# A field's lookups in four runs instead of seven phases, and the last eight gathered chunks added at the end

### What does this kernel compute?

```python
dense_out = jnp.maximum(dense_x @ w1 + b1, 0.0) @ w2 + b2
emb = jax.vmap(lambda t, idx: t[idx], in_axes=(0, 1), out_axes=1)(tables, sparse_x)
interaction = jnp.concatenate([emb.reshape(emb.shape[0], -1), dense_out], axis=1)
logits = jnp.maximum(interaction @ tw1 + tb1, 0.0) @ tw2 + tb2
return jax.nn.sigmoid(logits)
```

### Which lines change?

A field's seven phases are grouped into four runs, [0], [1, 2], [3, 4] and [5, 6]. At the start of a run TensorE does all projections of the next run in a row, then the chunks that wait, then all lookups of the run. There is one more buffer of turned tables (3 instead of 2) and of parts (4 instead of 3); the room comes from arrays laid over `picked_sum`. The picks of a field move to the start of the next field's first run, and keys, last columns and sums to runs as well. Chunks are scheduled by run; the last eight are held to the end, one before the picked values are added, the others behind, and the first three quarters of the columns go through the head before the last chunks are in.

```diff
@@ -73,10 +75,9 @@
     HALF = P // HALVES
     BANKS_HALF = BANKS // HALVES
     ORDER = [half * BANKS_HALF + k for k in range(BANKS_HALF) for half in range(HALVES)]
-    LEAD = 2
-    PART_SLOTS = LEAD + 1
+    PART_SLOTS = 4
     SLOTS = 3
-    TURNED_TABLES = 2
+    TURNED_TABLES = 3
     STEEP = 1024.0
     SPACE = 16
     KEY, NONE, HH, E1, DIGITS = 0, 1, 2, 3, 4
...
@@ -85,24 +86,32 @@
 
 
 
-    DENSE_PHASE = 3
-    SIDE_CLOSED = PHASES - 2
-    FIRST_PHASE, PHASE, LAST_PHASE, ADD, ISSUED, GATHER, LANDS = 13.0, 4.95, 1.8, 0.43, 5.0, 1.276, 4.5
-    chunks_of_phase, taken, time = [], 0, FIRST_PHASE
-    for m in range(PHASES):
-        s, i = divmod(m, FIELD_PHASES)
+    FIELD_RUNS = [[0], [1, 2], [3, 4], [5, 6]]
+    RUNS = [[s * FIELD_PHASES + i for i in run] for s in range(LOOKED_UP) for run in FIELD_RUNS]
+    BEGIN, MIDDLE, KEYS, END = range(len(FIELD_RUNS))
+    assert PAIRED == 6 and max(len(run) for run in RUNS) <= TURNED_TABLES
+
+
+
+    DENSE_RUN = 2
+    SIDE_CLOSED = len(RUNS) - 1
+    FIRST_RUN, RUN_TIMES, ADD, ISSUED, GATHER, LANDS = 16.0, (5.5, 9.15, 8.9, 5.2), 0.43, 5.2, 1.285, 4.5
+    FEW, MANY = (0, 1, 2, 1), (1, 3, 3, 0)
+    chunks_of_run, taken, time = [], 0, FIRST_RUN
+    for r in range(len(RUNS)):
+        s, i = divmod(r, len(FIELD_RUNS))
         here = []
-        while taken < len(CHUNKS) and DENSE_PHASE + 3 < m < SIDE_CLOSED and 0 < i < PAIRED and                 len(here) < (2 if s == LOOKED_UP - 1 else 1):
+        while taken < len(CHUNKS) and DENSE_RUN + 2 < r < SIDE_CLOSED and \
+                len(here) < (MANY if s == LOOKED_UP - 1 else FEW)[i]:
             tg, pair = CHUNKS[taken]
             last_gather = (tg * T4 + T4 - 1) * GATHERED + PAIRS[pair][-1] + 1
             if time < ISSUED + GATHER * last_gather + LANDS:
                 break
             here.append(taken)
             taken += 1
-        chunks_of_phase.append(here)
-        time += (PHASE if i < PAIRED else LAST_PHASE) + ADD * len(here)
+        chunks_of_run.append(here)
+        time += RUN_TIMES[i] + ADD * len(here)
     HELD = range(taken, len(CHUNKS))
-    HELD_TURNED = [HELD[0:2], HELD[2:TURNED]]
 
 
     def step_of(whole):
...
@@ -227,7 +236,7 @@
         projected_ps = [pb(f"projected_ps{k}") for k in range(2)]
         held_ps = projected_ps[(PHASES - 2) % 2]
         logits_ps = [dense_ps, looked_ps[0]]
-        END_COLS = [slice(0, BANK // 2), slice(BANK // 2, BANK)]
+        END_COLS = [slice(0, LAST_TG * P), slice(LAST_TG * P, BANK)]
 
         sparse_loaded = sem("sparse_loaded")
         first_loaded = sem("first_loaded")
...
@@ -479,37 +484,39 @@
                 columns_of(0, slice(q * BANK, (q + 1) * BANK), first_columns if n < BANKS - 1 else onehot_ready)
                 if n == 1:
                     high(0)
-            make_onehot(1)
-            high(1)
-            for m in range(PHASES):
-
-                s, i = divmod(m, FIELD_PHASES)
-                first = s * WHOLE + PAIR * (i + 1)
-                made = [first + k for k in range(PAIR)] if i < PAIRED and first < LOOKED_UP * WHOLE else []
-                if made:
-                    make_onehot(made[0])
-                if m + LEAD < PHASES:
-                    high(m + LEAD)
-                for w in made[1:]:
-                    make_onehot(w)
-                if m in STORE_PHASES:
-                    k = STORE_PHASES.index(m)
+            for w in range(1, SLOTS):
+                make_onehot(w)
+            for r, run in enumerate(RUNS):
+
+                made = [w + SLOTS for m in run if m % FIELD_PHASES < PAIRED for w in range(pairs(m) * PAIR - PAIR, pairs(m) * PAIR)
+                        if w + SLOTS < LOOKED_UP * WHOLE]
+                nexts = RUNS[r + 1] if r + 1 < len(RUNS) else []
+                for k in range(max(len(made), len(nexts))):
+                    if k < len(made):
+                        make_onehot(made[k])
+                    if k < len(nexts):
+                        high(nexts[k])
+                    if r == ROWS_RUN and k == 1:
+                        act.wait_ge(digits_stored[0], DMA)
+                        load_digits(act, 1, 0, row_bc[:, :, :].bitcast(f16), rows_loaded)
+                if r in STORE_RUNS:
+                    k = STORE_RUNS.index(r)
                     act.wait_ge(digits_turned, k + 1)
                     act.dma_start(digits_dram.rearrange("s k (p j) -> p s k j", p=P)[:, :, k, :],
                                   digitsT[:, k, :].rearrange("p (s j) -> p s j", j=SUB)).then_inc(digits_stored[k], DMA)
-                if m == ROWS_PHASE:
-                    act.wait_ge(digits_stored[0], DMA)
-                    load_digits(act, 1, 0, row_bc[:, :, :].bitcast(f16), rows_loaded)
-                if m == DENSE_PHASE + 2:
+                if r == DENSE_RUN + 1:
                     act.wait_ge(bottom_in_psum, 1)
                     act.activation(bottomT[:, :], dense_ps[0:QS * H_BOT, :], ACT.Relu, bias=b1_sb[:, 0:1])\
                        .then_inc(bottom_ready, 1)
-                if m == SIDE_CLOSED + 1:
+                if r == SIDE_CLOSED:
                     act.wait_ge(second_closed, 1)
                     act.activation(second_side[:, :], hidden_ps[UNITS:SIDES * UNITS, :], ACT.Copy).then_inc(second_taken, 1)
 
             def active_units(n):
-                act.wait_ge(sides_summed, n + 1)
+                if n == 0:
+                    act.wait_ge(sides_summed, 1)
+                else:
+                    act.wait_ge(held_summed, 2)
                 act.activation(active[:, END_COLS[n]], both_sides[:, END_COLS[n]], ACT.Relu).then_inc(active_ready, 1)
 
             def results(n):
...
@@ -519,12 +526,13 @@
                                logits_ps[n][0:QS, :].rearrange("p (g t j) -> p g t j", t=T4, g=TGS)[:, tgs, :, :],
                                ACT.Sigmoid, bias=tb2_sb[:, 0:1]).then_inc(result_ready, 1)
 
-            act.wait_ge(chunk_added, len(CHUNKS))
-            act.activation(held_second[:, :], held_ps[UNITS:SIDES * UNITS, 0:P], ACT.Copy).then_inc(held_taken, 1)
             act.wait_ge(head_weights, fill(HEAD_WEIGHTS))
             active_units(0)
+            results(0)
+            act.wait_ge(chunk_added, len(CHUNKS))
+            act.wait_ge(sides_summed, 2)
+            act.activation(held_second[:, :], held_ps[UNITS:SIDES * UNITS, 0:P], ACT.Copy).then_inc(held_taken, 1)
             active_units(1)
-            results(0)
             results(1)
 
         @block.vector
...
@@ -745,73 +753,79 @@
             turn_table(1)
             index_rows(slice(1, TILES), TILES - 1,
                        sparse_sb[:, :].rearrange("p (t f) -> p t f", f=F)[:, 1:TILES, 0:GATHERED])
-            lookup_digits(1, LOOKED_UP)
-            take(1)
-            difference(1)
             turn_table(2)
-            low(1)
-
-            for m in range(PHASES):
-                s, i = divmod(m, FIELD_PHASES)
-                if m + LEAD + 1 < PHASES:
-                    turn_table(m + LEAD + 1)
-                if m + LEAD < PHASES:
-                    take(m + LEAD)
-                if m + LEAD < PHASES:
-                    difference(m + LEAD)
-                if i == PAIRED and s < LOOKED_UP - 1:
+
+            for r, run in enumerate(RUNS):
+                s, i = divmod(r, len(FIELD_RUNS))
+                nexts = RUNS[r + 1] if r + 1 < len(RUNS) else []
+                turned = RUNS[r + 2] if r + 2 < len(RUNS) else []
+                if i == BEGIN and s:
                     for n in range(BANKS):
-                        pick(s, n)
-                if m == 0:
+                        pick(s - 1, n)
+                for m in nexts if r else nexts[0:1]:
+                    take(m)
+                for k in range(max(len(nexts), len(turned))):
+                    if r == 0 and k == 1:
+                        turn_table(turned[k])
+                        low(nexts[0])
+                        take(nexts[1])
+                        difference(nexts[1])
+                        continue
+                    if k < len(turned):
+                        turn_table(turned[k])
+                    if k < len(nexts):
+                        difference(nexts[k])
+                    if k > 0 and k - 1 < len(nexts):
+                        low(nexts[k - 1])
+                if r == 0:
+                    lookup_digits(1, LOOKED_UP)
                     turn_digits(0)
+                if r == 1:
                     whole_h()
-                if m == 1:
                     other_digits()
-                if m == 2:
                     end_digits()
                     turn_digits(1)
-                if m == 3:
+                if r == DENSE_RUN:
                     other_constants()
-                if m == DENSE_PHASE:
                     dve.wait_ge(dense_weights, fill(DENSE_WEIGHTS))
                     dve.tensor_copy(w2T_all[:, :, :], w2T[:, :].rearrange("p (o h) -> p o h", o=1)
```

(100 more changed lines are left out.)

### Where does the old version spend its time?

The page is one execution under the profiler, slowest core; times in us unless marked ns, Lnnn a source line. Parts: engine busy times, 40 slices in busy tenths (PEclk is TensorE's granted clock), DMA queues, the critical chain, the costliest instruction groups (busy, mean ns, idle before and its releaser), DMA issues.

```text
span 359.9 us, 5317 instructions
## 1 busy us (share of the span) xinstructions
PE 345.7 (96%) x1865; PEld 233.8 (65%) x1865; DVE 249.2 (69%) x494; ACT 264.8 (74%) x216; POOL 255.6 (71%) x270
## 2 busy tenths in 40 slices
PE   7759998999999999999999999999999999999996
PEld 3427755776677677756766776676677677757762
DVE  8866648546975796496769757846975796487623
ACT  3647956897789488859866884997798588859812
POOL 7777777777777777777777777777777777777200
PEclk9878998999999999999999999999999999999998
DMA  8897889659637933983496389449636943323100
GB/s 211 154 328 214 146 151 309 201 80 330 169 26 157 336 85 27 283 272 26 101 344 138 25 193 317 75 69 299 210 25 128 352 101 55 26 26 27 14 0 1
DMA packets 67255, 54.26 MB, mean 151 GB/s; under 512 B 19994, under 2 KB 63130, under 8 KB 67230
## 3 DMA queue, kind: packets, MB, share of 16 engines
q1 hardware_dynamic: 54860, 44.81, 39.3%
q0 software_dynamic: 8192, 8.40, 21.8%
q10 hardware_dynamic: 4178, 0.72, 1.1%
HBM read 53.74 MB, written 0.17 MB: 150 GB/s over the span
## 4 chain that ended last, share of the span: by engine, by line
PE 90%; SPq 4%; DMA 2%; ACT 1%; issue 1%; DVE 1%; ACTq 0%
PE looked_ps L876 64%; PE projected_ps L857 16%; PE hidden_ps L909 4%; DMA table_end<-in_L_rec_tables 2%; SPq L318 2%; PE looked_ps L888 2%; PE projected_ps L851 2%; PE hidden_ps L947 1%; SPq L365 1%; PE projected_ps L898 1%; ACT onehot L450 1%; PE hidden_ps L940 0%; DVE tableT L668 0%; SPq L331 0%; PE hidden_ps L930 0%
## 5 line engine op out<-in xcount | busy, mean ns | idle before, releaser
L422 POOL DMA_INDIRECT emb<-in_L_rec_tables,row_index x256 | 252.3, 986 | 78.9 <-issue 77.1
L450 ACT ACTIVATE onehot<-key,bias 128x2048 fp32r<-128x2048 int16 (+1 forms) x123 | 235.7, 1955 | 28.0 <-PE looked_ps L876 23.5
L876 PE MATMUL looked_ps<-onehot,parts 128*128 128x512 f32 x960 | 244.4, 406 | 2.6 <-DVE parts L695 2.3
L876 PEld LDWEIGHTS looked_ps<-onehot,parts 128*128 128x128 f32 x960 | 176.7, 191 | 63.9 <-issue 18.3
L668 DVE STREAM_TRANSPOSE tableT<-table 128x1024 f32<-128x1024 f32 x60 | 74.2, 1237 | 3.6 <-DMA table_end<-in_L_rec_tables 3.4
L857 PE MATMUL projected_ps<-tableT,w_bd 128*64 128x256 f32 x480 | 66.8, 400 | 5.2 <-DVE tableT L668 5.2
L674 DVE STREAM_TRANSPOSE own<-projected_ps 128x256 f32<-128x256 f32 x60 | 25.9, 432 | 57.0 <-PE projected_ps L857 56.5
L471 ACT ACTIVATE parts<-diff 128x256 fp32r<-128x256 f32 x60 | 24.6, 410 | 46.7 <-DVE diff L682 46.6
L857 PEld LDWEIGHTS projected_ps<-tableT,w_bd 128*64 128x64 f32 x480 | 29.7, 138 | 36.9 <-issue 23.0
L695 DVE TENSOR_TENSOR parts<-diff,parts 128x256 fp32r<-128x256 f32 x60 | 24.7, 412 | 9.8 <-ACT parts L471 9.7
L706 DVE SCALAR_TENSOR_TENSOR picked<-h_bc,part_f,looked_ps 128x512 f32<-128x512 f16 x36 | 24.5, 741 | 5.3 <-PE looked_ps L888 5.2
(11 more groups left out here) (106 smaller groups left out, 70.7 us busy)
## 6 DMA issues: line engine op xcount, KB each, us to landing
table<-in_L_rec_tables SPq DMA_DIRECT2D x9, 3072.0 KB
h_bc<-digits_dram SPq DMA_DIRECT2D x10, 512.0 KB, 4.6
emb<-in_L_rec_tables,row_index POOLq DMA_INDIRECT x256, 3.9
row_bc<-digits_dram SPq DMA_DIRECT2D x8, 512.0 KB
e_bc<-digits_dram SPq DMA_DIRECT2D x20, 128.0 KB, 5.4
table<-in_L_rec_tables SPq DMA_DIRECT2D x1, 1536.0 KB
table<-in_L_rec_tables SPq DMA_DIRECT2D x1, 1024.0 KB, 8.1
table<-in_L_rec_tables SPq DMA_DIRECT2D x1, 512.0 KB
```

Source lines behind the costliest of these rows:

```text
L422: pool.indirect_dma_start(out=emb[:, tg % BUFFERS, f, t4 * D:(t4 + 1) * D], out_offset=None, in_=rows_v, in_offset=bass.IndirectOffsetOnAx ...
L450: act.activation(onehot[:, (s * WHOLE + g) % SLOTS, cols], key[:, s % 2, cols], ACT.Sigmoid, bias=bias[:, g:g + 1], scale=-STEEP).then_inc ...
L876: last = pe.matmul(looked_ps[q][:, :], parts[:, m % PART_SLOTS, part, k * P:(k + 1) * P], onehot[:, (s * WHOLE + g) % SLOTS, q * BANK:(q + ...
```

### What were the times without the change?

| | |
|---|---|
| median of 3 runs (lowest to highest) | 360.32 us (360.12 to 363.11) |
| the profiled execution, its span | 361.83 us, 359.9 us |
| TensorE matmul, busy | 345.7 us, 96% |
| ScalarE, busy | 264.8 us, 74% |
| VectorE, busy | 249.2 us, 69% |
| GpSimd, busy | 255.6 us, 71% |
| mean granted TensorE clock | 0.978 |
| share of TensorE in the chain that ended last | 90% |
| indirect gathers, median from issue to landing | 3.9 us |
| one-hot of 2048 columns on ScalarE, mean | 1.955 us |
| turning a table, two steps, on VectorE, mean | 1.237 us |

### Did it help?

Change in run time: -2.8%.

The changed kernel took 351.82 us (median of 4 runs, 350.09 to 352.73), beside 361.41 us for the kernel before in the same comparison; the ratio is 0.972, 95% interval 0.968 to 0.976. It is faster, but by 9.6 us and not by the 15 of the prediction, and lies above the range. The profiled execution took 352.73 us with a span of 350.8 us.

The account below looks back on a forecast made before the run. TensorE bounded the lookups: 22 us saved over the fields, 2 us for four held chunks, 5 to 8 us given back, lookups ending near 333 us. Then GpSimd's gathers set the end; 345.5 us expected, 342 to 350.

Parts of the forecast that it names:

- the alternations: TensorE's changes between projections and lookups: seven per field become four, and the steady stretch is bound by TensorE.
- the wait for the picks: A field's first lookups took 4.48 us instead of 3.96; two projections in front would hide this 0.5 us.
- the price of an alternation: TensorE's steady stretch: 0.63 us per phase beyond the columns, taken as the cost of changing between kinds of matmul.
- the merge of the last two phases and the joint short projection: TensorE, each field: these save about 0.5 us together, beside 2 x 0.63 us for two full merges.
- late data would take back 5 to 8 us: VectorE and ScalarE near 90% busy in the shortened field, some tables and parts late: 5 to 8 us given back.
- the prediction's way to 365 us: Hardly deeper one-hot and parts buffers make TensorE wait 2 us or more per field, dropping its clock; slower chance 0.03.
- the end moves to the gathers: Kernel's end: GpSimd's last gather, issued until 335.2 us, lands near 338.5 and sets the end at 345 us.
- one chunk and the sums behind the last landing: Ending: turning the chunk 0.7, adding it 0.6, two sums 0.8, then 3.8 us from last sum to end.
- the 333 us of the prediction: TensorE's lookups would end near 333 instead of 350 us.

### Why was the prediction right in direction and too fast by 6 us?

**The main cause.** TensorE bounded the kernel before, and each change between two kinds of matmul, the fp32 projections and the fp32r lookups, cost it time. The change makes fewer of these changes, which saves some 0.87 us a field, and hides each field's wait for the picks, some 0.47 us; the lookups end 12.1 us sooner. The ending is 3.0 us longer, so the span is 9.1 us shorter. That the change of kind costs time by itself is shown: a single short fp32 matmul between the two halves of each double run, waiting for nothing, made the changed kernel 8.9 us slower, 0.48 us each, nearly all that the change had gained, while an fp32r matmul with eight times the columns in the same place cost 0.20 us. The kinds differ in type and in the piece of the weight array that they use; the rows point to the piece (sixteen lookups followed by lookups of the same type with 64 rows of weights take 3.89 us, as long as before a projection), but no run changes one alone.

**Right: what bounds, and the two gains.** The prediction named the alternations and the wait for the picks. The trace shows two phases in one run in 9.36 us where they took 9.82, and a field's first sixteen lookups in 3.92 us where they took 4.41. A matmul put in front of those lookups cost 0.81 us in the changed kernel but 0.34 us in the kernel before, so 0.47 us of it fell into a wait there. The measured 12.1 us are about 11 in the nine fields from the second on, about 2 for four chunks that moved behind the lookups (0.5 us each in the timeline), and 1.1 us lost in the first field. The wait and the merges, as sized in the next paragraph, give 12 us for the nine fields, 1 more than measured; where that 1 us went isn't shown. The second field's gain is also one of clock: from 57 to 63 us the granted clock was 0.72 in the kernel before, behind a wait, and 0.98 in the changed one.

**Mis-sized: the price of an alternation.** The prediction took all time beyond the columns, 0.63 us per phase, for the price of the change of kind, and so 2 x 0.63 us a field for two merges, 0.5 for the merge of the last two phases and the joint short projection, and 0.5 for the picks: 2.26 us a field, 22 us in ten fields. The timeline shows 0.46 us for the first merge and 0.26 for the second, whose short projection uses yet another piece of the weight array (9.06 us where two phases took 9.32). The last two phases give 0.15 (two projections in a row take 1.88 us, two single ones 2.03). So the merges give 0.87 us a field where 1.76 was predicted. With 0.47 for the picks, which was right, it's 1.34 us a field, 12 us in nine fields and nothing in the first. The rest of the 0.63 us stays in the stream: 32 lookups in a row take 7.48 us, and the second sixteen of them 7.48 - 3.89 = 3.59 us, 0.224 us each and not the 0.213 us that 512 columns take at the granted full clock of 2.4 GHz. The weight loads of the kernel before had told this: sixteen of them, back to back, took 3.54 us, 0.221 each. The Trainium skill (TensorE: Matmul & The Clock Gate, section Back-to-back issue gap) gives 518 cycles as the gap of a single matmul of 512 columns, 0.216 us at 2.4 GHz, which is near. For a stream of load and matmul pairs it gives about 0.131 us, which this trace doesn't bear out, with 0.224 us in its stream.

**Wrong: that late data would take back 5 to 8 us.** The prediction had VectorE and ScalarE near 90% busy and tables and parts coming late. In the steady stretch TensorE waits for no engine, with VectorE 73% and ScalarE 82% busy from 90 to 330 us and the granted clock at 1.00; so the prediction's way to 365 us, a wait in each field and a dropped clock, didn't come either. The loss is in the first field alone, 1.1 us, with a wait of 5.3 us for turned tables and one of 2.2 us for the last columns. Such waits did come when TensorE's order was changed and VectorE's wasn't: with only TensorE's second projection put back between the phases, the kernel took 369.94 us and its span was 17.2 us longer: 6.5 us for the alternations by their steps, and most of the rest, 10.3 us, in waits on VectorE. That the lookups' end was missed by only 4.8 us is in part luck: the merges and the picks were put at 22 us and gave about 11, and the 5 to 8 us given back were about 1.

**Wrong: that the end moves to the gathers.** This step put the end at 345 us. It left the last gather at 335.2 us and had the lookups end near 333. The last gather was issued by 331.5 us and its rows were in by 335 us, while the lookups ended at 337.8 us. Nothing at the end waited for a landing: with four chunks turned ahead of the picks, VectorE still waited 3.96 us for TensorE.

**Left out: the ending as a cost.** The prediction counted one chunk and the sums behind the last landing. In fact the picks (2.7 us) follow the lookups, and then seven chunks and both sums stand in VectorE's row, while TensorE adds the picked values. From the last short lookups to the end it is 13.7 us, 10.7 before. With four chunks turned and added ahead of the picks and no detour of the first columns through the head it is 11.9 us, and the time 350.23 us; the intervals of the two times overlap, so 1.8 us is the trace's figure alone. So the 5.3 us by which the profiled end misses the predicted 345.5 us (350.8 to 345.5) is this: lookups that end 4.8 us later than the 333 us of the prediction, and an ending that follows them instead of the gathers.

### What carries over to other kernels?

Where TensorE is busy all the time, compare a stretch of one kind of matmul with two half as long before pricing a merge: the part that stays in the stream isn't saved, and neither is a change that the merged run still makes inside. Put work that needs nothing in front of an instruction that waits for another engine, and move both engines' orders together. Before reshaping an ending for the resource that should come last, check by the trace which one will: here the ending was laid out for gathers that had landed.

### What was not expected of the hardware?

One fp32 matmul of 64 weight columns and 512 columns, which the profile shows as two instructions, took 0.95 us to the next start, about 4 x 512 columns at 2.4 GHz (0.853 us) and the change of kind behind it; an fp32r matmul of as many columns took 0.22 us in the stream. The Trainium skill (FP8 and Floating Point Precision, section TensorE Precision Notes) says that true fp32 takes four passes through the array, which agrees with this time.

Also, the gathers came sooner by 3.7 us (the last one issued by 331.5 instead of 335.2 us) though nothing in GpSimd's program was changed: one took 971 ns on average, and 986 before. What slowed them before was not tried.
